# Two chained layers with a signed correction, one core: coefficients spread on the chip, opening products split at M_lo, the opening reordered

**Profiler page.** How to read it: one execution, slowest core, us unless ns; L and a number is a source line. 1 busy time by engine, 2 the same in 40 slices (tenths; PEclk the granted TensorE clock), 3 DMA queues, 4 the chain that set the end, 5 groups by cost and what they waited for, 6 DMA issues and landing times.

```text
span 392.2 us, 7300 instructions
## 1 busy us (share of the span) xinstructions
PE 381.0 (97%) x2455; PEld 346.8 (88%) x2455; DVE 347.0 (88%) x339; ACT 258.7 (66%) x321; POOL 84.1 (21%) x95
## 2 busy tenths in 40 slices
PE   7998999999999999999999999999999999999996
PEld 7887999988899999999999999999999999999885
DVE  0988999889999999999999999999999999998930
ACT  3888689564676766677575776767655876755521
POOL 1210251643013030403004020322104030131000
PEclk9999999999999999999999999999999999999999
DMA  7999996787988799888998889999988999545411
GB/s 223 375 319 317 252 270 178 215 233 230 284 178 254 223 244 233 222 239 245 248 227 233 245 232 254 246 232 244 262 204 234 246 247 264 144 135 161 137 53 53
DMA packets 104408, 88.59 MB, mean 226 GB/s; under 512 B 49586, under 2 KB 90546, under 8 KB 104370
## 3 DMA queue, kind: packets, MB, share of 16 engines
q1 hardware_dynamic: 99552, 79.72, 77.2%
q10 hardware_dynamic: 4818, 8.40, 5.9%
HBM read 79.70 MB, written 8.39 MB: 225 GB/s over the span
## 4 chain that ended last, share of the span: by engine, by line
PE 79%; DVE 6%; DMA 5%; SPq 4%; issue 2%; ACT 2%; POOL 1%; ACTq 0%; POOLq 0%; DVEq 0%
PE second_ps L530 39%; PE first_ps L459 35%; PE first_ps L530 3%; DVE masks L792 2%; DMA natural<-in_L_cond_weight_dram 2%; DMA x_nat<-in_x_dram 2%; SPq L272 2%; DMA masks<-in_mask_Bx4096x_ik_dram 2%; SPq L247 1%; PE turn_ps L459 1%; DVE h_lo L800 1%; DVE M_lo L800 1%; PE second_ps L459 1%; POOL natural L362 1%; DVE natural L808 1%
## 5 line engine op out<-in xcount | busy, mean ns | idle before, releaser
L459 PE MATMUL first_ps<-x_lo,M_hi 128*128 128x256 f32 x416 | 115.5, 283 | 0.9 <-DVE M_lo L800 0.9
L459 PE MATMUL first_ps<-x_hi,M_lo 128*128 128x256 f32 x416 | 115.5, 283 | 0.2 <-DVE M_lo L800 0.2
L459 PE MATMUL first_ps<-x_hi,M_hi 128*128 128x256 f32 x416 | 115.6, 283 | 0.0
L614 ACT CAST M_hi<-masks 128x1024 fp32r<-128x1024 f32 (+1 forms) x57 | 57.5, 1009 | 67.5 <-DVE masks L792 54.6
L792 DVE SCALAR_TENSOR_TENSOR masks<-masks,coeffs,WT 128x1024 f32<-128x1024 f32 x60 | 77.9, 1299 | 16.6 <-ACT WT L594 10.3
L362 POOL TENSOR_TENSOR natural<-natural,ident 32x128 f32<-32x128 f32 x62 | 37.7, 608 | 200.4 <-DVE masks L792 151.8
L459 PEld LDWEIGHTS first_ps<-x_lo,M_hi 128*128 128x128 f32 x416 | 78.7, 192 | 2.0 <-DVE M_lo L800 1.1
L459 PEld LDWEIGHTS first_ps<-x_hi,M_hi 128*128 128x128 f32 x416 | 78.7, 192 | 1.2 <-ACT M_hi L614 0.3
L459 PEld LDWEIGHTS first_ps<-x_hi,M_lo 128*128 128x128 f32 x416 | 78.7, 192 | 0.4 <-DVE M_lo L800 0.4
L808 DVE STREAM_TRANSPOSE natural<-natural 128x1024 f32<-128x1024 f32 x62 | 76.4, 1237 | 1.8 <-POOL natural L362 1.8
L800 DVE TENSOR_TENSOR M_lo<-masks,M_hi 128x1024 fp32r<-128x1024 f32 (+1 forms) x57 | 68.4, 1200 | 3.0 <-ACT M_hi L614 2.9
(11 more groups left out here) (97 smaller groups left out, 568.3 us busy)
## 6 DMA issues: line engine op xcount, KB each, us to landing
natural<-in_L_cond_weight_dram SPq DMA_DIRECT2D x248, 128.0 KB, 3.6
masks<-in_mask_Bx4096x_ik_dram SPq DMA_DIRECT2D x60, 512.0 KB, 5.7
out_dram<-out_sb ACTq DMA_DIRECT2D x32, 256.0 KB, 3.7
x_nat<-in_x_dram SPq DMA_DIRECT2D x160, 32.0 KB, 3.3
W_nat<-in_L_cond_W_dram SPq DMA_DIRECT2D x8, 512.0 KB, 9.8
x_nat<-in_x_dram SPq DMA_DIRECT2D x4, 512.0 KB, 6.0
natural<-in_mask_Bx4096x_ik_dram SPq DMA_DIRECT2D x4, 512.0 KB, 9.8
natural<-in_x_dram SPq DMA_DIRECT2D x2, 512.0 KB, 9.2
```

The lines of the kernel that those rows point to most:

```text
L459: return nc.tensor.matmul(acc(b, u), left, right, start=(k == 0 and u % 2 == 0 and j == begins), stop=(k == K - 1 and u % 2 == 1 and j == ...
L614: done = nc.scalar.copy(part.rearrange("p u (a j) -> p a u j", j=SQ), whole[:, :, u0:u0 + part.shape[1], :])
```

**Old kernel.**

| | before |
|---|---|
| time, median of 3 (range) | 393.13 us (392.55 to 394.36) |
| span of the profiled execution | 392.2 us |
| PE busy | 381.0 us (97%) |
| DVE busy | 347.0 us (88%) |
| ACT busy | 258.7 us (66%) |
| POOL busy | 84.1 us (21%) |
| waits of PE, the whole list added up | 7.8 us |
| sign on ScalarE, mean of one | 1056 ns |
| rounding of M on ScalarE, mean of one | 1009 ns |

**Task.**

```python
def _L0_cond_ref(hidden_states, W, b, coeff, mask):
    output = jnp.einsum('bsi,oi->bso', hidden_states, W) + b
    sign = (2 * mask - 1).astype(hidden_states.dtype)
    diff = jnp.einsum('bsi,bio->bso', hidden_states, sign)
    return output + diff * coeff[:, None, None]

def _L1_cond_ref(x, weight, adapter_ids):
    w = weight[adapter_ids]
    return jnp.einsum('bsi,boi->bso', x, w)
x = x + _L0_cond_ref(x, L0_cond_W, L0_cond_b, condB_coeff, mask)
x = x + _L1_cond_ref(x, L1_cond_weight, itok_B_3_7)
```

**Patch.** It does three things. The coefficients were broadcast to 128 partitions by the transfer itself; now the transfer brings 8 numbers to 8 partitions, VectorE spreads each along its row, TensorE turns the block, and VectorE copies it to coeffs. Each product of the opening, and of chunks 16 to 19, is split in high(n), which needs x and M_hi (all x_hi·M_hi, then all x_lo·M_hi), and low(n), which needs M_lo; before, chunks 0, 1 and 3 had an order of their own and the others took unit after unit. And the lists of all five engines up to chunk 19 are written anew: transfers of W and the second x earlier than before, x ahead of mask 0, the bias from SyncE and late, the fillers of TensorE cut from 20, 11, 6 and 2 to 11, 2, 11 and 2, the work of round_h and rest_h cut in pieces, second(1, 0) and second(1, 1) among chunks 16 to 19. The loop that wrote the rest of the order now begins at chunk 20. GpSimd's list is unrolled; in it only the early rest_w(8) moves, from behind add_diagonal(9) to behind add_diagonal(11). Left out of the diff below are the lists of ScalarE and VectorE behind their first lines, the list of GpSimd, and the end of that of SyncE.

```diff
+LOOP = 20
...
-HIGH_FIRST = (0, 1, 3)
...
+        coeff_column, coeff_rows = out_sb[:B, 0, :1], out_sb[:B, 1, :P]
...
 
+            def load_bias():
+                sp.wait_ge(bias_cleared, 1)
+                for a in range(GRP):
+                    sp.dma_start(bias_rows[a * SQ:a * SQ + K, :],
+                                 bias[a * Q:(a + 1) * Q].rearrange("(u j) -> u j", j=SQ)
+                                 ).then_inc(bias_loaded, DMA)
+
             load_W(0)
+            load_x(0, 0)
             load_mask(0)
-            load_x(0, 0)
             load_W(1)
             load_mask(1)
             load_mask(2)
+            load_W(2)
             load_x(1, 0)
-            load_W(2)
             load_mask(3)
+            load_W(3)
             load_mask(4)
+            load_W(4)
             load_mask(5)
-            load_W(3)
-            load_W(4)
             load_mask(6)
+            load_x(0, 1)
+            load_W(5)
             load_mask(7)
             load_mask(8)
-            load_x(0, 1)
             load_x(1, 1)
-            load_W(5)
             load_mask(9)
             load_W(6)
             load_mask(10)
+            load_mask(11)
+            load_W(7)
             load_unit(0)
...
                 return nc.tensor.matmul(acc(b, u), left, right, start=(k == 0 and u % 2 == 0 and j == begins),
                                         stop=(k == K - 1 and u % 2 == 1 and j == ends))
 
-            def products_high_first(n):
+            def high_units(n, units):
+
                 b, k = chunk_of(n)
                 hi, lo = x_part(x_hi, h_hi, b), x_part(x_lo, h_lo, b)
-                (_, M_h), (_, M_l) = M_hi_place(b, k)[0], M_lo_place(b, k)[0]
+                _, M_h = M_hi_place(b, k)[0]
+                for u in units:
+                    product(b, k, u, 0, M_h[:, u, :], hi[:, k, :], 0, 2)
+                if k % 4 == 0:
+                    pe.wait_ge(x_done, half_count(b, k // 4) + 1)
+                for u in units:
+                    product(b, k, u, 1, M_h[:, u, :], lo[:, k, :], 0, 2)
+
+            def high(n):
+
+                b, k = chunk_of(n)
+                _, M_h = M_hi_place(b, k)[0]
                 pe.wait_ge(M_hi_done, n + 1)
-                if k == 0:
-                    pe.wait_ge(x_hi_done, half_count(b, 0) + 1)
-                for u in range(M_h.shape[1]):
-                    product(b, k, u, 0, M_h[:, u, :], hi[:, k, :], 0, 2)
+                if k % 4 == 0:
+                    pe.wait_ge(x_hi_done, half_count(b, k // 4) + 1)
+                if (b, k) == (1, 0):
+
+                    pe.wait_ge(x_done, half_count(1, 0) + 1)
+                units = range(M_h.shape[1])
+                if (b, k) == (2, 0):
+
+                    high_units(n, (4, 5, 6, 7))
+                    pe.wait_ge(out_taken, 3)
+                    high_units(n, (0, 1))
+                    pe.wait_ge(out_taken, 4)
+                    units = (2, 3)
+                high_units(n, units)
+
+            def low(n):
+
+                b, k = chunk_of(n)
+                hi = x_part(x_hi, h_hi, b)
+                _, M_l = M_lo_place(b, k)[0]
                 pe.wait_ge(M_done, n + 1)
-                for u in range(M_h.shape[1]):
-                    product(b, k, u, 1, M_l[:, u, :], hi[:, k, :], 0, 2)
-                if k == 0:
-                    pe.wait_ge(x_done, half_count(b, 0) + 1)
-                for u in range(M_h.shape[1]):
-                    done = product(b, k, u, 2, M_h[:, u, :], lo[:, k, :], 0, 2)
-                return done
+                for u in range(M_l.shape[1]):
+                    done = product(b, k, u, 2, M_l[:, u, :], hi[:, k, :], 0, 2)
+                done.then_inc(first_done, 1)
 
             def products(b, k, parts_hi, parts_lo):
                 hi, lo = x_part(x_hi, h_hi, b), x_part(x_lo, h_lo, b)
                 (u0, M_h), (_, M_l) = parts_hi, parts_lo
-                order = range(M_h.shape[1])
-                if b == 2 and k == 0:
-
-                    order = [4, 5, 6, 7, 0, 1, 2, 3]
-                for v in order:
+                for v in range(M_h.shape[1]):
                     u = u0 + v
-                    if b >= 2 and k == 0 and u % 2 == 0:
-
-                        if b > 2:
-                            pe.wait_ge(h_done, K * (b - 1) + u + 2)
-                        elif u < 4:
-                            pe.wait_ge(out_taken, 3 + u // 2)
+                    if b > 2 and k == 0 and u % 2 == 0:
+                        pe.wait_ge(h_done, K * (b - 1) + u + 2)
                     for j, (left, right) in enumerate(((M_h[:, v, :], lo[:, k, :]), (M_h[:, v, :], hi[:, k, :]),
                                                        (M_l[:, v, :], hi[:, k, :]))):
                         done = product(b, k, u, j, left, right, 0, 2)
...
 
             pe.wait_ge(ident_steps, 2)
-            keep_busy(20)
+            keep_busy(11)
+            pe.wait_ge(coeffs_spread, 1)
+            nc.tensor.transpose(first_ps[:, 3, :B], coeff_rows, ident[:B, :B]).then_inc(coeffs_turned, 1)
+            keep_busy(2)
             turn_W(0)
+            turn_x(0, 0)
             keep_busy(11)
-            turn_x(0, 0)
-            keep_busy(6)
             turn_W(1)
             keep_busy(2)
-            first(0)
+            high(0)
+            low(0)
+            turn_W(2)
             turn_x(1, 0)
-            turn_W(2)
-            first(1)
-            first(2)
+            high(1)
+            low(1)
             turn_W(3)
-            first(3)
+            high(2)
+            high(3)
             turn_W(4)
-            first(4)
+            high(4)
+            low(2)
+            low(3)
             turn_x(0, 1)
-            first(5)
+            low(4)
+            high(5)
+            high(6)
             turn_W(5)
-            first(6)
+            low(5)
+            low(6)
             turn_x(1, 1)
-            first(7)
-            first(8)
+            high(7)
+            low(7)
+            high(8)
             turn_W(6)
-            first(9)
+            high(9)
+            low(8)
+            low(9)
             turn_W(7)
-            first(10)
+            high(10)
+            high(11)
             rest(0)
-            first(11)
+            low(10)
             rest(1)
+            low(11)
             rest(2)
+            high(12)
+            low(12)
+            high(13)
+            low(13)
             rest(3)
+            high(14)
             rest(4)
-            first(12)
-            first(13)
-            first(14)
-            first(15)
             rest(5)
+            low(14)
             rest(6)
+            high(15)
+            low(15)
             rest(7)
             second(0, 0)
             second(0, 1)
+            second(0, 2)
             turn_x(2, 0)
-            second(0, 2)
+            second(0, 3)
             turn_x(2, 1)
-            second(0, 3)
-
-            for n in range(OPEN, CHUNKS):
+            high(16)
+            high(17)
+            low(16)
+            low(17)
+            second(1, 0)
+            high(18)
+            high(19)
+            low(18)
+            low(19)
+            second(1, 1)
+
+            for n in range(LOOP, CHUNKS):
                 b, i = n // K, n % K
                 first(n)
                 if i % 2:
...
-            nc.scalar.dma_start(coeffs[:, :], coeff.rearrange("(a b) -> a b", a=1).to_broadcast([P, B])
-                                ).then_inc(coeffs_loaded, DMA)
+            nc.scalar.dma_start(coeff_column, coeff.rearrange("(b a) -> b a", a=1)).then_inc(coeffs_loaded, DMA)
             nc.scalar.dma_start(ids_row[:, :], ids.rearrange("(a b) -> a b", a=1)).then_inc(ids_loaded, DMA)
-            act.wait_ge(bias_cleared, 1)
-            for a in range(GRP):
-                nc.scalar.dma_start(bias_rows[a * SQ:a * SQ + K, :],
-                                    bias[a * Q:(a + 1) * Q].rearrange("(u j) -> u j", j=SQ)
-                                    ).then_inc(bias_loaded, DMA)
+            copy_WT(0)
             sign(0)
-            copy_WT(0)
             round_x(0, 0)
             round_M(0)
...
+            def turn_bias():
+                dve.wait_ge(bias_loaded, DMA * GRP)
+                nc.vector.transpose(bias_col[:, :], bias_rows[:, :]).then_inc(bias_turned, 1)
+
             dve.wait_ge(coeffs_loaded, DMA)
+            nc.vector.tensor_copy(coeff_rows, coeff_column.to_broadcast([B, P])).then_inc(coeffs_spread, 1)
+            dve.wait_ge(coeffs_turned, 1)
+            nc.vector.tensor_copy(coeffs[:, :], first_ps[:, 3, :B]).then_inc(coeffs_ready, 1)
+            dve.wait_ge(coeffs_ready, 1)
             add_sum(0)
             rest_x(0, 0)
             rest_M(0)
```

More of the change, by code:

```diff
@@ L26 @@
 OPEN_RING = 6
+LOOP = 20
 TURNS = ("W0", "W1", "W2", "W3", "W4", "x01", "W5", "x11", "W6", "W7")
-HIGH_FIRST = (0, 1, 3)
 EARLY_POOLED = (1, 3, 4, 6, 8)
-EARLY_AT = {1: 3, 3: 4, 4: 6, 6: 7, 8: 9}
 def build(nc, x, coeff, ids, mask, W, bias, weight, out):
```

(241 more changed lines are left out.)

**Predicted.** TensorE was taken as the bound, hardly waiting behind 120 us. Of 5.8 us of waits, 3.8 us recovered, less 0.2 us at the start and 0.3 us for new waits, gave 3.3 us: 389.8 us, range 387.3 to 393.2 us.

**After the run.** Run time stayed within half a per cent, up by 0.44%.

The changed kernel takes 395.11 us (median of 20 executions, 392.71 to 397.33) against 392.89 us before (20 executions, 392.55 to 394.36): a ratio of 1.0044 (95% interval 1.0028 to 1.0061; this ratio and those below are estimates over all executions, not quotients of the two medians). It became a little slower, and its times spread over 4.6 us where those of before spread over 1.8 us. The profiled execution of the first trace is the fastest of the 20: 392.71 us, span 390.9 us, 1.8 us between the two. If the same 1.8 us belong to the trace of before, with its span of 392.2 us, that execution took about 394.0 us (an estimate), more than the median of 392.89 us. So the two traces set a short execution against a long one: they show where a lead was won and mostly lost again, and flatter its size. A second trace, further down, shows a slower execution of the changed kernel.

What follows compares the result with a forecast made beforehand.

Steps and rivals of the forecast that it cites:

- The opening: TensorE's waits behind 12.1 us: splitting products at M_lo and earlier W recover two thirds of 5.8 us, 3.8 us.
- the share of two thirds: Part of the 5.8 us of TensorE waits behind 12.1 us taken as recoverable: 3.8 us, as not all can go.
- The first product: Start of TensorE's products: at 12.0 to 12.5 us, against 12.10 us before, a loss of about 0.2 us.
- The coefficients: Before add_sum starts at 9.64 us: they stay off the first product's path, with some microseconds to spare.
- that TensorE keeps what it wins: Behind 120 us: TensorE hardly waits, busy 268.99 of 272.00 us, so the change can only recover time in the opening.
- new waits among chunks 16 to 19: Where the second products now run among these chunks: a guessed loss of 0.3 us.
- The rival that was named: ScalarE's and VectorE's fixed orders: one late transfer stalls all behind, TensorE loses 3 us net, 396 us; slower given 0.12.

**Why the prediction was wrong.**

The forecast was 389.8 us, in a range of 387.3 to 393.2 us; the kernel took 395.11 us against 392.89 us.

**The main cause.** The new lists bring TensorE to the second layer 2.9 to 4.7 us earlier, and the same lists lose more behind it, because from chunk 16 on they give the buffers of the second matrix back late. VectorE takes rest_w(9) and rest_w(10) only behind two other steps, turn_w(11) and add_sum(18), and GpSimd takes rest_w(8) behind add_diagonal(11) instead of add_diagonal(9). Each unit of the matrix is loaded into the buffer that such a rest sets free, by a list that issues in order. In the trace of the fastest execution that list stood still for 6.8 us for the rest on GpSimd (before, 1.3 us), the transfers fell to a share of 0.02 between 90 and 95 us, VectorE then waited 4.38 us for a unit, and TensorE waited 2.95 us for M_lo in front of chunks 20 and 21. With these three steps alone moved forward the kernel took 391.55 us, a ratio of 0.9952 (0.9931 to 0.9974) to the kernel before, where the change as made had 1.0044 (1.0028 to 1.0061). With the units also ahead of the blocks of x it took 390.64 us, ratio 0.9931 (0.9910 to 0.9952). These times show the cause. The traces of the two show no wait for M_lo, but in both TensorE came to chunk 20 2.3 to 2.9 us later than in the changed kernel's fastest execution, so a faster execution may still have one.

**The opening: right.** The prediction said that splitting the products at M_lo and bringing W earlier would recover two thirds of 5.8 us of waits, 3.8 us. The second layer started at 73.09 us before, in an execution of about 394.0 us (an estimate from its span of 392.2 us), and at 68.39 us, 4.70 us earlier, in the fastest execution of the changed kernel. In all seven traces that have the new opening, of the changed kernel and of its variants, it started at 68.39 to 70.18 us, 2.9 to 4.7 us earlier, 3.8 us in the middle one (69.27 us). That the forecast is met this closely is in part luck: nothing was given for the share of two thirds, and 0.87 of the 5.8 us lay at 100.57 us, behind the opening.

**The first product: about as forecast.** A loss of about 0.2 us was expected at the start, with the first product at 12.0 to 12.5 us. In the fastest execution it came at 11.82 us, against 12.10 us before; in the seven traces it came at 11.82 to 12.91 us, with 12.33 us in the middle. It goes with the landing of mask 0: the first sign started at 8.24 us in the fastest execution and at 9.33 us in the trace with the latest product.

**The coefficients: right.** They were said to stay off the path. In the trace of the fastest execution they were ready at 4.6 us, and the first add_sum started at 9.40 us, held by the sign.

**The step that failed: that TensorE keeps what it wins.** The prediction read, from TensorE's 268.99 busy us of 272.00 behind 120 us, that nothing there could take the gain back, and put 0.3 us, as a guess, on new waits among chunks 16 to 19. In the fastest execution the waits behind the start of the second layer were 3.47 us, and in a slower one 4.50 us; before, 0.87 us lay there. Among chunks 16 to 19 they came to 0 and 1.10 us, for ScalarE's copies of finished output; the waits for M_lo from chunk 20 on came to 2.95 and 3.40 us, where the prediction had nothing. The fully busy TensorE of the kernel before only meant that TensorE was the last to arrive; VectorE was ahead of it by a margin that the busy share does not show. At the M_lo of chunk 17 the margin was nothing: TensorE waited 0.87 us for it. At that of chunk 21 it was about 2.7 us, an estimate: VectorE had it ready at 120.44 us, and TensorE, which began chunk 20 at 120.23 us and takes 2.9 us for a chunk, wanted it near 123.1 us. A lead of 3.8 us is more than that even with VectorE on its old timetable, and VectorE fell behind it: in the fastest execution this M_lo was ready at 121.70 us, 1.3 us later than before.

**What was not in the sum at all: the clock behind a wait.** In a slower execution the granted clock was 1.00 until a wait of 1.83 us for M_lo at 135 us, then 0.75, 0.50 and 0.90 in three stretches of 2 us, which cost 1.7 us. A mean clock of 0.996 or lower turned up in 17 of 29 executions of the changed kernel (median 395.28 us, against 393.4 us for the other 12) and in none of 49 of the kernel before. So where the clock stays up the change comes out about even, and with the fallen clock and the longer waits of the other executions the median is 2.2 us behind. A stretch at 0.50 is TensorE at 1.2 GHz and one at 1.00 is 2.4 GHz. The Trainium skill, in "TensorE: Matmul & The Clock Gate", section "Part 1: The HAM clock gate", says that the slow level is the default and that activity releases it; the traces agree in that each fall between 20 and 380 us stands in or behind a wait of TensorE, of 1.52 to 4.86 us.

**The rival that was named** (one late transfer stalls the fixed orders, TensorE loses 3 us more than it gains, 396 us) came close in mechanism and in time. What it lacked is why a transfer is late: not the transfers' bandwidth, but the place in another engine's list of the step that frees the buffer.

**What stays open.** How the step from the changed kernel (ratio 1.0044 at first, 1.0024 in a second measurement) to the one with the three early rests (0.9952) splits among the rests is not settled: the rest on GpSimd moved alone gave 393.70 us, a ratio of 1.0008 (0.9981 to 1.0034), which overlaps both measurements of the changed kernel. The two rests on VectorE were not tried alone. Unit 14 ahead of x, alone, gave 394.59 us, with no gain that five executions show (ratio 1.0028, 0.9990 to 1.0066). Nor is the whole lead kept with the early rests: of some 3.8 us the median shows 1.4 us with the three rests and 2.3 us with the units moved too. In the traces of both, with rest_w(9) ahead of turn_w(11), TensorE waits 1.52 us for ScalarE's copy near 97 us, where the two traces of the changed kernel have 0 and 0.69 us, and the clock falls behind that wait. Both traces are of long executions; where a short one loses the rest of the lead is open.

**What to carry to other kernels.**

That a bottleneck engine is fully busy says nothing of how far ahead its suppliers are. Before counting a gain there as kept, look for the margin of the next engine at the same place, and for every step that gives a buffer back: where it stands in its engine's list sets when the next load is issued, and a load list that issues in order passes one late release on to all loads behind it. When a change moves one engine forward by some us, the releases have to move forward with it.

**What the runs showed of the hardware.**

The clock of TensorE fell behind waits of only 1.5 to 1.9 us in an otherwise dense stretch: to 0.75 and 0.50 behind a wait of 1.83 us at 135 us in the second trace of the changed kernel, to 0.79 and 0.50 behind one of 1.92 us at 134 us with unit 14 ahead of x, and, with the rests and the units moved, to 0.68 and 0.50 in the two stretches from 96 us on, behind a wait of 1.52 us. It does not fall each time: behind waits of 1.79 us at 122 us in the first trace and of 1.57 us at 122 us in the second it stayed at 1.00. Added up over the stretches of 2 us below 1.00, each of these three falls cost 1.7 us: 2 x (0.25 + 0.50 + 0.10), 2 x (0.21 + 0.50 + 0.14) and 2 x (0.32 + 0.50 + 0.04) us. So a wait on TensorE costs its own length and, in some executions, 1.7 us more. This can be part of why the changed kernel's times spread over 4.6 us. The opening is another, as the second layer starts anywhere from 68.39 to 70.18 us in the seven traces.
